# New half-step places for every engine's events in a gated graph network and Mamba kernel, and one more product with C on GpSimd

## The edit

Steps are counted in halves: an event at h stands in step h // 2, ahead of the step's scan work (decay on ScalarE, product with C on VectorE and GpSimd, sum over states on TensorE) where h is even and behind it where h is odd. On VectorE the scan itself stands ahead of both halves, on GpSimd the making of dbu. Every event has a place of its own on each engine that takes part in it. `LATE_C` is gone. `ON_DVE` has 20 steps in place of 21, so GpSimd takes 12 products with C in place of 11. The gate of the graph network's state on VectorE and the two GpSimd operations on delta and du get separate places; ScalarE's copy into xnT waits for the projections that read the last one.

```diff
-AT_SQUARES, AT_RSTD, AT_NORM, AT_T0, AT_ROUND, ROUND_STEPS = 0, 0, 3, 3, 5, 8
-AT_A, AT_Z_GATE, AT_R, AT_R_GATE, AT_HV, AT_H, AT_T = 0, 3, 3, 4, 5, 6, 7
-AT_X1, AT_RSTD2, AT_NORM2, AT_TURN2 = 29, 29, 30, 31
-AT_U = (0, 4, 9, 12)
-U_TAPS, U_TANH, U_GATE = 1, 2, 3
-AT_X, X_KEEP = 17, 0
-AT_DT = (19, 20, 21, 22)
-AT_Z = (26, 27, 29, 30)
-AT_LN = 25
-AT_DELTA = (25, 26, 28, 29)
-AT_CAP = (27, 29)
-AT_GATE3 = 2
-AT_OUT = (2, 2, 3, 5, 5, 8, 9, 9)
-AT_ADD = 10
-ON_DVE = (0, 1, 3, 5, 6, 7, 9, 10, 12, 13, 15, 16, 18, 20, 21, 23, 25, 26, 27, 28, 29)
-LATE_C = (1, 3, 6, 9, 10, 12, 16, 20, 21, 23, 25)
+ACT_SQUARES = 3
+ACT_NORM = 7
+PE_T0 = 8
+ACT_T0 = 10
+PE_A = (11, 27, 44)
+ACT_A = (11, 28, 43)
+PE_ZG = (13, 28, 45)
+ACT_ZG = (13, 32, 47)
+PE_R = (18, 32, 49)
+ACT_R = (17, 33, 49)
+DVE_R = (17, 34, 51)
+PE_HV = (19, 35, 54)
+ACT_HV = (20, 38, 54)
+DVE_DIFF = (20, 38, 54)
+DVE_GATED = (21, 38, 54)
+DVE_H = (23, 40, 54)
+PE_T = (25, 41, 57)
+ACT_T = (25, 42)
+ACT_X1 = 57
+POOL_RSTD = (4, 57)
+ACT_NORM2 = 59
+PE_TURN2 = 61
+ACT_TURN2 = 63
+PE_U = (0, 4, 18, 25)
+ACT_U = (2, 7, 17, 26)
+PE_TAPS = (1, 10, 20, 27)
+ACT_UT = (3, 12, 24, 31)
+DVE_U = (4, 14, 23, 31)
+PE_X = 34
+ACT_X = 36
+PE_DT = (36, 39, 43, 44)
+ACT_DT = (40, 41, 42, 47)
+ACT_EXP = (42, 45, 47, 49)
+ACT_LN = 51
+POOL_DELTA = (52, 53, 55, 56)
+POOL_DU = (53, 55, 56, 58)
+DVE_CAP = (54, 61)
+PE_Z = (50, 56, 60, 61)
+ACT_ZT = (52, 56, 62, 63)
+DVE_Z = (52, 56, 61, 62)
+PE_OUT = (6, 7, 9, 11, 13, 16, 17, 19)
+ACT_ADD = 22
+DVE_Y = (24, 41, 51, 69)
+SUM_NEXT = ()
+ON_DVE = (1, 3, 5, 6, 7, 10, 12, 13, 16, 18, 20, 21, 23, 24, 25, 26, 27, 28, 29, 31)
...
@@ TensorE
+            def half_step(gn, pr, tl, h):
+                if gn:
+                    gnn(gn, h)
+                if pr:
+                    u_proj(pr, h)
+                for part in range(len(PE_OUT)):
+                    if tl and h == PE_OUT[part]:
+                        out_part(tl, part)
+                if pr:
+                    proj(pr, h)
...
                 for n in range(STEPS):
-                    if gn:
-                        gnn(gn, n)
-                    if pr:
-                        u_proj(pr, n)
-                    if n < 2 and tl:
-                        state_sum(tl, STEPS - 2 + n)
-                    if n >= 2 and sc:
-                        state_sum(sc, n - 2)
+                    half_step(gn, pr, tl, 2 * n)
+                    sums(sc, tl, n)
...
+                    half_step(gn, pr, tl, 2 * n + 1)
@@ VectorE
                     if sc:
                         scan(sc, n)
-                    if sc and n in ON_DVE and n not in LATE_C:
+                    half_step(gn, pr, sc, tl, 2 * n)
+                    if sc and n in ON_DVE:
                         times_c(sc, n)
...
+                    half_step(gn, pr, sc, tl, 2 * n + 1)
...
-                    if sc and n in LATE_C:
-                        times_c(sc, n)
@@ GpSimd
                     if pr and n + AHEAD >= STEPS:
                         input_rows(pr, n + AHEAD - STEPS)
+                    half_step(gn, pr, 2 * n)
...
                     if sc and n and n - 1 in ON_POOL:
                         times_c(sc, n - 1)
-                    if pr and n in AT_DELTA:
-                        step_pair(pr, AT_DELTA.index(n))
...
+                    half_step(gn, pr, 2 * n + 1)
```

More of the change, by code:

```diff
@@ L311, in build @@
         N_SPLIT = 1 + N_CB + N_CU
[L314 to L318, removed]
+        AT_WIN = [at[k] // 2 for k in range(ROUNDS)
+                  for at in (PE_A, PE_ZG, PE_R, PE_HV, PE_T)][3:3 + N_WIN] + [PE_HV[2] // 2]
+        AT_WF = [18 + i for i in range(N_WF)]
+        AT_SPLIT = (1, 2)
+        AT_DIAG = 2
         def win_bank(use):
@@ L489, in turn_in, with gnn @@
                 return last
-            def gnn(g, n):
+            def gnn(g, h):
                 def bank(use):
                     wait(pe, gnn_read, GU * g.n + use)
-                if n == AT_T0:
+                if h == PE_T0:
                     pe.wait_ge(normed, 2 * g.n + 1)
@@ L498, in gnn @@
                     turn_in().then_inc(gnn_mm, 1)
-                if n == AT_TURN2:
+                if h in PE_A:
+                    k = PE_A.index(h)
+                    bank(1 + 5 * k)
+                    for f in range(F):
+                        for b in range(GB):
+                            last = mm(gb[:, f, b * L:(b + 1) * L], h_tok[:, b, f * P:(f + 1) * P],
+                                      adj_sb[:, :], start=True, stop=True, skip_group_check=True)
+                    last.then_inc(gnn_mm, 1)
+                if h in PE_ZG:
+                    k = PE_ZG.index(h)
+                    bank(2 + 5 * k)
+                    gates(w3s, a_sb, True, False)
+                    gates(u3, hT, False, True).then_inc(gnn_mm, 1)
+                if h in PE_R:
+                    k = PE_R.index(h)
+                    bank(3 + 5 * k)
+                    gates(w43, a_sb, False, True).then_inc(gnn_mm, 1)
+                if h in PE_HV:
+                    k = PE_HV.index(h)
+                    bank(4 + 5 * k)
+                    gates(w5s, a_sb, True, False)
+                    gates(u5h, tr, False, True).then_inc(gnn_mm, 1)
+                if h in PE_T:
+                    k = PE_T.index(h)
+                    bank(5 + 5 * k)
+                    gt = gb[:, :, :].rearrange("p a w -> p (a w)")
+                    if k == ROUNDS - 1:
+                        mm(gt, ident[:, :], xin[:, g.par, :, :].rearrange("p b d -> p (b d)"),
+                           start=True, stop=False, skip_group_check=True)
+                    for b in range(GB):
+                        for f in range(F):
+                            o = gt[:, b * D + f * P:b * D + (f + 1) * P]
+                            state = hT[:, f, b * L:(b + 1) * L]
+                            if k == ROUNDS - 1:
+                                last = mm(o, state, ident[:, :], start=False, stop=True, skip_group_check=True)
+                            else:
+                                last = nc.tensor.transpose(o, state, ident[:, :])
+                    last.then_inc(gnn_mm, 1)
+                if h == PE_TURN2:
                     pe.wait_ge(normed, 2 * g.n + 2)
@@ L502, in gnn @@
                     turn_in().then_inc(gnn_mm, 1)
[L503 to L541, removed]
             def in_proj(bank, first):
@@ L551, in in_proj, with u_proj @@
                 return last
-            def u_proj(g, n):
-                if n in AT_U:
-                    p = AT_U.index(n)
+            def u_proj(g, h):
+                if h in PE_U:
+                    p = PE_U.index(h)
                     if p == 0:
@@ L564, in u_proj @@
                     in_proj(pb[:, :, :], 2 * p).then_inc(u_mm, 1)
-                if n - U_TAPS in AT_U:
-                    p = AT_U.index(n - U_TAPS)
+                if h in PE_TAPS:
+                    p = PE_TAPS.index(h)
                     pe.wait_ge(u_kept, NU * g.n + p + 1)
@@ L579, in u_proj, with proj @@
                     last.then_inc(conv_mm, 1)
-            def proj(g, n):
-                if n in AT_Z:
-                    p = AT_Z.index(n)
+            def proj(g, h):
+                if h in PE_Z:
+                    p = PE_Z.index(h)
                     if p == 0:
@@ L593, in proj @@
                     in_proj(z_bank(p), C + 2 * p).then_inc(z_mm, 1)
-                if n == AT_X:
+                if h == PE_X:
                     pe.wait_ge(u2_done, NU * g.n + NU)
@@ L599, in proj @@
                     last.then_inc(x_mm, 1)
-                if n in AT_DT:
-                    p = AT_DT.index(n)
+                if h in PE_DT:
+                    p = PE_DT.index(h)
                     if p == 0:
@@ L642, in out_part @@
                 bank = yp[:, 1, :, :]
-                b, c0 = divmod(part * GB * C // len(AT_OUT), C)
+                b, c0 = divmod(part * GB * C // len(PE_OUT), C)
                 if part == 0:
@@ L649, in out_part @@
                            start=(i == 0), stop=False, skip_group_check=True)
-                for c in range(c0, c0 + GB * C // len(AT_OUT)):
+                for c in range(c0, c0 + GB * C // len(PE_OUT)):
                     last = mm(bank[:, b, :], sz2[:, g.par, c, b * L:(b + 1) * L], wf[:, c, :],
                               start=False, stop=False, skip_group_check=True)
-                if part == len(AT_OUT) - 1:
+                if part == len(PE_OUT) - 1:
                     pe.wait_ge(x1_saved, 16 * g.n + 16)
@@ L658, in out_part, with sums @@
                        start=False, stop=True, skip_group_check=True).then_inc(out_mm, 1)
+            def half_step(gn, pr, tl, h):
[8 more added lines that the diff above has]
+                    proj(pr, h)
+            def sums(sc, tl, n):
+                for m in (n - 3, n - 2):
+                    if n != (m + 3 if m % STEPS in SUM_NEXT else m + 2):
+                        continue
```

(176 more changed lines are left out.)

## What the kernel has to compute

```python
# graph network, in_mat = out_mat = adj
for _ in range(3):
    av = concat([adj @ h, adj @ h])
    z = sigmoid(lin(av, w3) + lin(h, u3))
    r = sigmoid(lin(av, w4) + lin(h, u3))
    hv = tanh(lin(av, w5) + lin(r * h, u5))
    h = (1 - z) * h + z * hv
# mamba
u, z = split(x @ W_in.T)
u = silu(causal_conv4(u) + conv_b)
dt, B, C = split(u @ W_xproj.T)
delta = softplus(dt @ W_dt.T + b_dt)
h[t] = exp(delta[t] * A) * h[t-1] + (delta[t] * u[t]) * B[t]      # per channel and state
y[t] = sum over states of h[t] * C[t]  + u[t] * D
out = (y * silu(z)) @ W_out.T
```

## Baseline

| | before |
|---|---|
| time, median of 3 | 4158.54 us |
| profiled execution, time / span | 4163.73 / 4161.8 us |
| TensorE matmul busy, mean granted clock | 3598.5 us (86%), 0.93 |
| VectorE busy | 3594.7 us (86%) |
| GpSimd busy | 3565.7 us (86%) |
| ScalarE busy | 2867.3 us (69%) |
| chain that ended last, by engine | PE 67%, ACT 11%, DVE 7%, DMA 5%, POOL 4% |

### Its profile

One profiled execution on the slowest core, in us unless ns is written; L12 is line 12 of the kernel. 1 busy time (PEld: TensorE's weight loads), 2 busy tenths in 40 slices (PEclk: granted clock), 3 DMA queues, 4 the chain that ended last, 5 costly groups with the idle time before them and its releaser, 6 DMA issues.

```text
span 4161.8 us, 60224 instructions
## 1 busy us (share of the span) xinstructions
PE 3598.5 (86%) x21344; PEld 2459.2 (59%) x21344; DVE 3594.7 (86%) x2597; ACT 2867.3 (69%) x6883; POOL 3565.7 (86%) x1707
## 2 busy tenths in 40 slices
PE   6788889998888988889999888899988899988864
PEld 3565556666555666556666655666655566665532
DVE  2168999999899998898899999999889999989998
ACT  2367777767777777777676777777677767677764
POOL 0079998899998899998889999888999988989998
PEclk9999999999999999998999999999999999999976
DMA  2034443443444343444344434434344434434442
GB/s 102 13 88 108 105 110 86 101 110 99 105 103 105 83 113 92 107 105 107 84 105 107 102 100 106 105 82 116 90 110 105 108 84 105 107 101 102 102 113 58
DMA packets 404303, 409.32 MB, mean 98 GB/s; under 512 B 42238, under 2 KB 390655, under 8 KB 403489
## 3 DMA queue, kind: packets, MB, share of 16 engines
q1 hardware_dynamic: 404000, 405.48, 38.7%
HBM read 320.38 MB, written 76.55 MB: 95 GB/s over the span
## 4 chain that ended last, share of the span: by engine, by line
PE 67%; ACT 11%; DVE 7%; DMA 5%; POOL 4%; issue 4%; SPq 1%; DVEq 0%; POOLq 0%; ACTq 0%
PE gb L479 22%; PE pb L574 10%; PE yp L637 9%; PE pb L547 6%; PE yp L651 5%; DMA xin<-in_x 5%; PE pb L597 3%; POOL dbu L1067 3%; PE yp L626 3%; ACT dA L853 2%; PE pb L609 2%; DVE dA L992 2%; ACT tz L755 2%; DVE hc L1002 2%; PE gb L509 2%
## 5 line engine op out<-in xcount | busy, mean ns | idle before, releaser
L1067 POOL TENSOR_TENSOR dbu<-du,bc 128x1024 f32<-128x1024 f32 x1024 | 2401.1, 2361 | 315.5 <-DVE hs L992 153.9
L853 ACT ACTIVATE dA<-d,par 128x256 f32<-128x256 f32 x4096 | 1703.5, 467 | 345.0 <-DVE hc L1002 312.1
L992 DVE TENSOR_TENSOR_SCAN dA<-dA,dbu 128x1024 f32<-128x1024 f32 x672 | 1536.3, 2286 | 31.5 <-ACT dA L853 31.5
L1002 DVE TENSOR_TENSOR hc<-dA,bc 128x1024 f32<-128x1024 f32 x672 | 820.6, 1221 | 58.2 <-PE yp L637 40.5
L1084 POOL TENSOR_TENSOR hs<-hs,bc 128x1024 f32<-128x1024 f32 x352 | 830.7, 2360 | 3.3 <-DVE hs L992 3.3
L992 DVE TENSOR_TENSOR_SCAN hs<-dA,dbu 128x1024 f32<-128x1024 f32 x352 | 803.0, 2281 | 21.3 <-ACT dA L853 21.3
L547 PE MATMUL pb<-xnT,win 128*128 128x256 f32 x1536 | 458.6, 432 | 87.2 <-issue 79.4
L574 PE MATMUL pb<-u_sb,cw 128*128 128x256 f32 (+3 forms) x2048 | 477.6, 379 | 19.3 <-ACT u_sb L804 18.8
L637 PE MATMUL yp<-hc,ksum 128*32 128x256 f32 x5376 | 440.0, 410 | 7.2 <-DVE hc L1002 7.2
L574 PEld LDWEIGHTS pb<-u_sb,cw 128*128 128x128 f32 x2048 | 371.9, 190 | 91.0 <-ACT u_sb L804 36.2
L547 PEld LDWEIGHTS pb<-xnT,win 128*128 128x128 f32 x1536 | 302.3, 215 | 195.1 <-issue 135.3
(11 more groups left out here) (148 smaller groups left out, 4684.6 us busy)
## 6 DMA issues: line engine op xcount, KB each, us to landing
du<-du_rows SPq DMA_DIRECT2D x1024, 128.0 KB, 3.2
d<-d_rows SPq DMA_DIRECT2D x1024, 128.0 KB, 2.8
bc<-bc_rows SPq DMA_DIRECT2D x256, 128.0 KB, 2.9
d_rows<-delta SPq DMA_DIRECT2D x32, 768.0 KB, 3.8
du_rows<-du SPq DMA_DIRECT2D x32, 768.0 KB, 6.6
xin<-in_x SPq DMA_DIRECT2D x32, 256.0 KB, 7.1
x1b<-x SPq DMA_DIRECT2D x32, 256.0 KB, 2.3
du_rows<-du SPq DMA_DIRECT2D x32, 256.0 KB, 2.1
```

Source lines behind the costliest of these rows:

```text
L853: last = fn(dA[:, n % 2, r, :], d4[:, qt % 2, c % CQ * R + r, :], ACT.Exp, scale=col("alog", n * R + r))
L992: nc.vector.tensor_tensor_scan(dst, a, dbu[:, dbu_slot(g, n), :, :].rearrange("p s w -> p (s w)"), 0.0, ALU.mult, ALU.add).then_inc(scanne ...
L1002: tt(hc[:, hc_slot(g, n), :, :], dA[:, n % 2, :, :], bc[:, g.par, 1, q, :].unsqueeze(1).to_broadcast([P, R, W]), ALU.mult).then_inc(hc_don ...
L1067: tt(dbu[:, dbu_slot(g, n), :, :], du4[:, qt % 2, c % CQ * R:c % CQ * R + R, :], bc[:, g.par, 0, q, :].unsqueeze(1).to_broadcast([P, R, W] ...
```

## Timing with the edit

Slower: a run takes 3.4% more time than it did.

The changed kernel takes 4300.79 us (median of 4 runs, 4297.02 to 4301.35) against 4159.46 us; the ratio is 1.0338, 95% interval 1.032 to 1.0356. It is 141 us slower, where 109 us less was forecast.

What follows compares the result with a forecast made beforehand. The body was taken as GpSimd's busy time plus its waits: 113.7 + 6 = 119.7 us, 3.4 us less. Over 32 bodies 110 us go, 4158.5 to 4048, say 4050 us; range 3950 to 4180.

Steps and rivals of the forecast that it cites:

- Busy times: Steady body: moving one product with C adds 2.36 us to GpSimd, giving 113.7, and takes 1.22 off VectorE, giving 110.5.
- The waits of GpSimd fall from 11.8 to about 6 us a body: GpSimd in the steady body: new places remove about half its waiting, making the body 119.7 us, 3.4 less.
- waits for scans: GpSimd waiting for VectorE's scans, 8.2 us a body; products placed nearer their scans were to shorten this.
- wait for du rows from memory: GpSimd waiting for du rows, 2.4 us a body, which no new place was expected to help.
- half of the rest: GpSimd's waits other than for du rows: half was expected to remain, within the forecast of about 6 us a body.
- VectorE's wait for the graph network's tanh: VectorE's wait ahead of tr, 30.0 us in 1000, 3.7 a body; named as partly why scans are late.
- strongest way to the other side: In-order queues, above all TensorE's: waits merely exchanged, staying 11.8 us; added product costs 76 us, 4234 us; slower chance 0.24.

## Afterwards

### Why the prediction was wrong

The forecast was 4050 us, faster; measured were 4300.79 against 4159.46.

The main cause of the slowdown is a place in TensorE's in-order queue. In each of the 32 steps of a body TensorE adds up one step's product with C. In the changed kernel it reaches the sum of step 19 (sum 19) before GpSimd has made that product, stands idle for 3.1 us of each body with ready work behind the sum, and then runs that work at the half clock (granted clock 0.53 over 10.93 us); delta products, decays and scans come late. With that one sum a step later, nothing else changed, the kernel took 4177.3 us, 123 of the 141 us back; with sum 2 later too, 4150.84 us.

- *Busy times.* With one product with C moved from VectorE to GpSimd, the forecast took 113.7 us of GpSimd and 110.5 of VectorE a body; 113.6 and 110.0 were measured. This held.
- *The waits of GpSimd fall from 11.8 to about 6 us a body.* This is the step that failed: they rose to 14.6 (128.2 less 113.6). Half of the waits for scans, 8.2 us a body, were to go; these rose to 12.2. The wait for du rows from memory, taken as fixed at 2.4, fell to 1.0. (By the forecast's own terms, 2.4 and half of the rest, the waits would have been 6.5 to 7.1 and not 6.) The step was argued from the waits of GpSimd and VectorE alone, as if the new places could only shorten them. VectorE's wait for the graph network's tanh did fall (13.9 us in 1000 instead of 30.0), and steps 10 to 19 of the scan gained 4.4 us a body. But steps 5 to 9 lost 4.3 and steps 20 to 23 lost 4.9. The loss in steps 20 to 23 came of the wait at sum 19: with that sum later they took 13.6 us, 13.2 before the change. Of the loss in steps 5 to 9 only 1.0 us came back with both sums later; what holds the rest is open. Even with both sums later GpSimd's waits were 9.7 us a body, and the body was as long as before the change (123.16 us against 123.17): the drop to 6 was not there to be had from these places. The profile before had a hint: the chain that ended last was TensorE for 67%, and TensorE was nearly as busy as the others, 110.3 us a body. Before, it came to GpSimd's sums with the product ready (in the first 30 of the 32 groups it stood in front of one of them once, for 0.6 us); whether that stays so with new places and a product more on GpSimd is a question the forecast never asked.
- *Only busy time and waits were summed; the clock was left out.* The forecast had no term for TensorE's busy time, and it rose by 3.2 us a body for the same matmuls. By the mean granted clock (0.94, 0.92 and 0.96; twice its distance from 1, times the body) some 15 us of a body ran at the half clock before, 20 after, and 10 with sum 19 later. With that sum moved TensorE's busy time fell by 4.4 us, to 109.0, and its idle time did not fall (14.8 and 15.2 us), so in its own account all of the gain is in faster matmuls. For one link the rows tell the wait from the clock. The third delta product, whose read on ScalarE stands ahead of the decay for scan 22, ended 6.45 us after the start of the matmuls ahead of the idle time in the changed kernel, and 1.78 us after it with sum 19 later; of the 4.67 us between, 3.12 are the wait, 0.61 the sum itself and 0.94 the half clock. For the body as a whole the runs do not separate the clock from the order of the work behind the wait: the one move changed both.
- *The strongest way to the other side* was rightly named, waits exchanged "on the in-order queue of TensorE above all", but priced at 4234 us as if the waits would merely stay at 11.8 us a body; they grew to 14.6, and the mean granted clock fell from 0.94 to 0.92.
- *Products and places.* Each part alone was slower: the products at the old places 4270.72 us, the places with the old products 4265.72. The 3.1 us wait at sum 19 needs both: it is absent with the old places and 0.75 us with the old products. In the changed kernel GpSimd takes products at steps 14, 15 and 17, and ends product 19 8.4 us behind its scan (4.8 before). At the old places the same products left it 4.9 us behind; there steps 10 to 19 of the scan take 41.2 us, and in the changed kernel 34.9, which leaves GpSimd less time to catch up; that this is why is argued from these times, not tried. With the old places GpSimd's product is paid in full (113.6 us busy and 12.7 of wait). What the places alone lose with the old products was not taken further: it is 4.1 us a body by the starts of the scans; the largest parts are 4.8 us lost in steps 5 to 9, 2.1 lost in steps 20 to 23 and 3.2 gained in steps 10 to 19. Nor was a later sum tried with the old products or in the kernel before, so how much of the 123 us it would give there is not known.

The first theory after the result, that events of ScalarE hold up the decays, was wrong too: with five such events moved behind the next decay the kernel took 4315.85 us. The wait of the scans for decays (83.5 us in 1000, 13.3 before) was the last link, not the cause.

Behind one 3.12 us wait at sum 19 the mean granted clock is 0.53 over 10.93 us, and 0.50 to 0.53 in each of 19 bodies. The Trainium skill, "TensorE: Matmul & The Clock Gate", section "HAM oscillation — how this bites in real kernels", tells of a kernel whose waits between bursts of matmuls put the array back to half rate each time; behind this wait the trace agrees. GpSimd's product took 2.36 us and VectorE's 1.22, a factor of 1.93. The Trainium skill, "GPSIMD Engine Reference", section "3.1 Elementwise — side-by-side cycle accounting", has a two-input elementwise operation (an f32 add) 1.96 times slower on GpSimd than on VectorE; the trace is close to it.

### What to carry to other kernels

When places in several in-order queues are dealt out anew, go through each wait of the engine that leads the chain and ask whether its operand is there by then, and what stands behind it: here 3.8 us in front of one sum stood in a body only 1.0 us longer than before the change (124.2 us), and 3.1 us in front of another, with the work behind it that the next scans needed, cost 3% of the kernel. When a wait in a profile grows, follow it back one engine further before moving the event that shows it; moving the last link only moved the wait. And count a matmul engine's idle time at the price of the slower matmuls that may follow it.

### What was not expected of the hardware

Idle times of much the same length in front of a sum came with very different stretches at the half clock. Behind the 3.11 us in front of sum 19 the granted clock was 0.50 to 0.53 over the next 10.93 us in each of 19 bodies. With sum 19 later there were 3.76 us in front of sum 22, and 0.72 to 0.86 over the next 10.93 us; in the window below, around one of them, it was 0.72. Behind the 1.3 us in front of sum 2 it stayed at 1.00 in 17 of 19 bodies.

```profile
2170.50:2182.00 11.50, 10.23 (x49) 6.49 (x49) 6.65 (x7) 6.46 (x12) 8.50 (x6) 0.72 0.00 0
```

So the length of the one idle time did not settle how long the half clock lasted; what did is not shown. A body that waits as long in total (14.8 us idle in the changed kernel, 14.7 with both sums later) can have 5 us less TensorE busy time (113.4 and 108.4 us, at 0.92 and 0.97).
